# Macaron block: moving value copies, bias adds and low parts off VectorE, and projections in halves between the row maxima

### What is the reference?

```python
x = x + 0.5 * ffn(layernorm(x))
x = x + attn(layernorm(x))
x = x + 0.5 * ffn(layernorm(x))

# attn: 4 batches, 16 heads of 8 features, 512 tokens
aperture   = sigmoid(x @ Wa + ba)
expression = sigmoid(x @ We + be)
inner, outer, v = heads(x @ Wi), heads(x @ Wo), heads(x @ Wv)
a = softmax(inner @ outer.T / sqrt(8))
a = a * aperture[..., :, None] * expression[..., None, :]
a = a / (a.sum(-1) + 1e-8)
out = rotated(a @ v) @ Wout
```

### What was edited?

- ScalarE copies values and gates out of their banks (`copy_vae`); GpSimd adds the two gate biases in place, for 12 tiles and then for 4 (`bias_and_one`), and the exponentials of the gates are taken in the same two pieces.
- For batches 2 and 3 TensorE adds the product of the negated identity and the high part to the projection's bank (`subtract_hi`), and ScalarE copies what is left as the low part (`copy_qk_lo`). VectorE keeps the low parts of batches 0 and 1, the first of them one batch earlier in its order.
- The projections of batches 1 to 3 stand in halves between the maxima of steps 0 and 1; the one of queries and keys of batch 1 comes ahead of batch 2's transposes.
- Nine products of zeros (`keep_busy`) stand at the first projection.

```diff
@@ sync
-                sp.wait_ge(hi_stored[0][qk], 16)
-                sp.wait_ge(lo_stored[0][qk], 16)
+                sp.wait_ge(parts_stored[0][qk], 32)
@@ gpsimd
-            pool.wait_ge(gate_exp_ready, 1)
-            nc.gpsimd.tensor_scalar(gate_one, gate_exp, 1.0, None, ALU.add).then_inc(gate_one_ready, 1)
+            def bias_and_one(n, tiles):
+
+                pool.wait_ge(vae_ready, 2 * (B - 1) + 2 * n)
+                gates = vae[:, tiles, D:]
+                bias = bias_row[:].unsqueeze(1).broadcast_to([P, tiles.stop - tiles.start, 2 * H])
+                nc.gpsimd.tensor_tensor(gates, gates, bias, ALU.add).then_inc(bias_added, 1)
+                pool.wait_ge(gate_exp_ready, n + 1)
+                nc.gpsimd.tensor_scalar(gate_one[:, tiles], gate_exp[:, tiles], 1.0, None, ALU.add).then_inc(gate_one_ready, 1)
+
+            bias_and_one(0, slice(0, T - C))
+            bias_and_one(1, slice(T - C, T))
@@ scalar
+            def copy_qk_lo(b):
+
+                for qk in range(2):
+                    act.wait_ge(hi_subtracted, 2 * (b - 2) + qk + 1)
+                    act.wait_ge(parts_stored[b % 2][qk], 32 * (b // 2))
+                    nc.scalar.copy(part_lo[:, b % 2, qk, :], ps[:, 4 + qk, :]).then_inc(qk_lo_ready, 1)
+
+            def copy_vae(b):
+                for w in range(2):
+                    n = 2 * b + w
+                    act.wait_ge(vae_projected, n + 1)
+                    nc.scalar.copy(vae[:, 2 * n:2 * n + 2, :], ps[:, 6 + w, 0:2 * (D + 2 * H)].rearrange("p (t f) -> p t f", t=2)
+                                   ).then_inc(vae_ready, 1)
             root(1, 3)
             copy_qk_hi(1)
+            copy_vae(0)
             copy_xnT(1, 3)
             copy_qk_hi(2)
+            copy_qk_lo(2)
+            copy_vae(1)
+            copy_vae(2)
+            gate_exps(0, slice(0, T - C))
             copy_qk_hi(3)
+            copy_qk_lo(3)
             copy_max_rows(0, 0)
-            act.wait_ge(vae_ready, T // 2)
-            nc.scalar.activation(gate_exp, vae[:, :, D:], ACT.Exp, scale=-1.0).then_inc(gate_exp_ready, 1)
+            copy_vae(3)
+            gate_exps(1, slice(T - C, T))
@@ vector
-                if b == B - 2:
+                if b == B - 3:
                     split_qk_lo(0)
             norm_apply(1, B - 1, steps)
-            dve.wait_ge(attention_consts, 1)
-            add_bias(0)
             split_qk_lo(1)
-            add_bias(1)
-            split_qk_lo(2)
-            add_bias(2)
             take_maxima(0, range(MAX_UNITS))
-            split_qk_lo(3)
             take_maxima(1, range(MAX_UNITS // 2))
-            add_bias(3)
-            take_maxima(1, range(MAX_UNITS // 2, MAX_UNITS))
             dve.wait_ge(gate_one_ready, 1)
             nc.vector.reciprocal(expression[:, 0:C], gate_one[:, 0:C, H:]).then_inc(gates_ready, 1)
+            take_maxima(1, range(MAX_UNITS // 2, MAX_UNITS))
+            dve.wait_ge(gate_one_ready, 2)
@@ tensor
+            def subtract_hi(b):
+
+                if b == 2:
+                    pe.wait_ge(minus_made, 1)
+                for qk in range(2):
+                    pe.wait_ge(qk_hi_ready, 2 * b + qk + 1)
+                    nc.tensor.matmul(ps[:, 4 + qk, :], minus_ident[:], part_hi[:, b % 2, qk, :], start=False, stop=True,
+                                     skip_group_check=True).then_inc(hi_subtracted, 1)
+            def keep_busy(bank, count):
+
+                for _ in range(count):
+                    nc.tensor.matmul(ps[:, bank, :], zeros[:, 0:P], zeros[:], start=True, stop=True)
+
+            keep_busy(3, 6)
             turn_xn(1, 0)
+            keep_busy(3, 3)
             project_qk(0)
             turn_xn(1, 1)
+            project_qk(1)
             turn_xn(1, 2)
             project_vae(0)
-            project_qk(1)
-            project_vae(1)
             turn_xn(1, 3)
             project_qk(2)
-            project_vae(2)
@@ tensor, the maxima of steps 0 and 1
             first_maxima(0, range(RING))
+            subtract_hi(2)
+            first_maxima(0, range(3, 5))
+            project_vae(1, (0,))
+            first_maxima(0, range(5, 7))
+            project_vae(1, (1,))
+            first_maxima(0, range(7, 9))
+            project_vae(2, (0,))
+            first_maxima(0, range(9, 11))
+            project_vae(2, (1,))
+            first_maxima(0, range(11, 13))
             project_qk(3)
-            first_maxima(0, range(RING, MAX_UNITS))
+            first_maxima(0, range(13, MAX_UNITS))
+            subtract_hi(3)
             pe.wait_ge(vae_ready, 2 * 3)
             turn_max(0, 0, None)
-            first_maxima(1, range(MAX_UNITS // 2))
-            project_vae(3)
-            first_maxima(1, range(MAX_UNITS // 2, MAX_UNITS))
+            first_maxima(1, range(3))
+            project_vae(3, (0,))
+            first_maxima(1, range(3, 5))
+            project_vae(3, (1,))
+            first_maxima(1, range(5, MAX_UNITS))
```

More of the change, by code:

```diff
@@ L83, in macaron_block @@
         earlier = sb("earlier", [P, P], F16)
+        minus_ident = sb("minus_ident", [P, P], F32R)
         ones = sb("ones", [P, P], F16)
@@ L89, in macaron_block @@
         wvae_sb = sb("wvae_sb", [P, D + 2 * H])
-        bias_row = sb("bias_row", [P, D + 2 * H])
+        bias_row = sb("bias_row", [P, 2 * H])
         wout_sb = sb("wout_sb", [P, D])
@@ L223, in macaron_block @@
         qk_projected, qk_hi_ready, qk_lo_ready = sem("qk_projected"), sem("qk_hi_ready"), sem("qk_lo_ready")
-        hi_stored, lo_stored = ([by(2, f"{name}_stored{u}_") for u in range(2)] for name in ("hi", "lo"))
-        vae_projected, vae_ready = sem("vae_projected"), sem("vae_ready")
+        parts_stored = [by(2, f"parts_stored{u}_") for u in range(2)]
+        hi_subtracted, minus_made = sem("hi_subtracted"), sem("minus_made")
+        vae_projected, vae_ready, bias_added = sem("vae_projected"), sem("vae_ready"), sem("bias_added")
         gate_exp_ready, gate_one_ready, gates_ready = sem("gate_exp_ready"), sem("gate_one_ready"), sem("gates_ready")
@@ L307, in _ @@
                              (wvae_sb[:, D + H:], We), (wout_sb[:], Wout),
-                             (bias_row[:, D:D + H], ba.rearrange("(a h) -> a h", a=1).broadcast_to([P, H])),
-                             (bias_row[:, D + H:], be.rearrange("(a h) -> a h", a=1).broadcast_to([P, H]))):
+                             (bias_row[:, 0:H], ba.rearrange("(a h) -> a h", a=1).broadcast_to([P, H])),
+                             (bias_row[:, H:], be.rearrange("(a h) -> a h", a=1).broadcast_to([P, H]))):
                 sp.dma_start(dst, src).then_inc(attn_weights_loaded, 16)
@@ L328, in store_parts @@
             def store_parts(b):
-                for half, (parts, ready, stored) in enumerate(((part_hi, qk_hi_ready, hi_stored), (part_lo, qk_lo_ready, lo_stored))):
+                for half, (parts, ready) in enumerate(((part_hi, qk_hi_ready), (part_lo, qk_lo_ready))):
                     for qk in range(2):
@@ L334, in store_parts @@
                         sp.dma_start(twice.rearrange("n r t -> r n t"),
-                                     parts[:, b % 2, qk, :].bitcast(F32).unsqueeze(1).broadcast_to([P, 2, S])).then_inc(stored[b % 2][qk], 16)
+                                     parts[:, b % 2, qk, :].bitcast(F32).unsqueeze(1).broadcast_to([P, 2, S])).then_inc(parts_stored[b % 2][qk], 16)
             def load_stacks(b, g):
@@ L371, in _ @@
                 for qk in range(2):
-                    sp.wait_ge(hi_stored[u][qk], 16 * B // 2)
-                    sp.wait_ge(lo_stored[u][qk], 16 * B // 2)
+                    sp.wait_ge(parts_stored[u][qk], 32 * B // 2)
             with sp.Fori(0, B - 1) as b:
@@ L418, in attention_constants @@
             def attention_constants():
-                nc.gpsimd.memset(bias_row[:, 0:D], 0.0).then_inc(pool_consts, 1)
+                nc.gpsimd.tensor_scalar(minus_ident[:], ident[:], -1.0, None, ALU.mult).then_inc(minus_made, 1)
                 nc.gpsimd.memset(v_ext[:], 0.0).then_inc(pool_consts, 1)
-                pool.wait_ge(pool_consts, 4)
+                pool.wait_ge(pool_consts, 3)
                 nc.gpsimd.memset(v_ext[:, :, :, :, DH + 1:DH + 2], 1.0).then_inc(attention_consts, 1)
@@ L472, in _ @@
             pool.wait_ge(attention_consts, 1)
-            pool.wait_ge(gate_exp_ready, 1)
-            nc.gpsimd.tensor_scalar(gate_one, gate_exp, 1.0, None, ALU.add).then_inc(gate_one_ready, 1)
-            pool.wait_ge(gate_one_ready, 1)
+            def bias_and_one(n, tiles):
[5 more added lines that the diff above has]
+                nc.gpsimd.tensor_scalar(gate_one[:, tiles], gate_exp[:, tiles], 1.0, None, ALU.add).then_inc(gate_one_ready, 1)
+            pool.wait_ge(attn_weights_loaded, 16 * 8)
+            bias_and_one(0, slice(0, T - C))
+            bias_and_one(1, slice(T - C, T))
+            pool.wait_ge(gate_one_ready, 2)
```

(19 more changed lines are left out.)

### Where does the old version spend its time?

One profiled execution on the slowest core, in us unless ns is written; L12 is line 12 of the kernel. 1 busy time (PEld: TensorE's weight loads), 2 busy tenths in 40 slices (PEclk: granted clock), 3 DMA queues, 4 the chain that ended last, 5 costly groups with the idle time before them and its releaser, 6 DMA issues.

```text
span 471.1 us, 7748 instructions
## 1 busy us (share of the span) xinstructions
PE 400.4 (85%) x2220; PEld 214.9 (46%) x2220; DVE 382.7 (81%) x875; ACT 233.9 (50%) x441; POOL 56.2 (12%) x105
## 2 busy tenths in 40 slices
PE   3606999999888999999999999999988049999995
PEld 2503456776453543333333333333436015567764
DVE  6598967789889888988999899987545889767883
ACT  3400443342532167777777777778873005343322
POOL 2720002212000210000000000000004600021210
PEclk9999999999897579999999999999997559999999
DMA  6200011223077811111111111100200000112103
GB/s 169 59 0 1 0 35 38 65 67 89 28 276 233 324 36 46 53 52 51 47 51 53 52 44 52 45 1 3 68 1 0 0 1 1 35 33 67 44 24 90
DMA packets 25768, 27.49 MB, mean 58 GB/s; under 512 B 3920, under 2 KB 17488, under 8 KB 25680
## 3 DMA queue, kind: packets, MB, share of 16 engines
q1 hardware_dynamic: 25744, 27.20, 18.7%
HBM read 17.08 MB, written 9.98 MB: 57 GB/s over the span
## 4 chain that ended last, share of the span: by engine, by line
PE 79%; DVE 13%; ACT 4%; issue 2%; DMA 1%; DVEq 0%; ACTq 0%
PE ps L1211 14%; PE ps L1221 13%; PE ps L1196 7%; PE ps L1040 6%; PE ps L1078 6%; PE ps L1061 3%; PE ps L1063 3%; PE ps L1062 3%; DVE heads_out L739 3%; PE ps L1093 3%; PE ps L1094 3%; DVE values L736 3%; ACT probs L630 2%; PE ps L1003 2%; DVE neg_max L849 2%
## 5 line engine op out<-in xcount | busy, mean ns | idle before, releaser
L849 DVE TENSOR_REDUCE neg_max<-ps 128x1 f32<-128x512 f32 x256 | 160.8, 680 | 14.0 <-PE ps L1196 13.9
L630 ACT ACTIVATE probs<-ps 128x512 f32<-128x512 f32 x256 | 137.2, 602 | 42.4 <-PE ps L1211 41.2
L1196 PE MATMUL ps<-stacks 63*128 63x512 f32 x256 | 106.3, 498 | 1.5 <-DVE neg_max L849 1.1
L1211 PE MATMUL ps<-stacks 64*128 64x512 f32 x256 | 94.9, 461 | 4.7 <-ACT probs L630 4.6
L1211 PEld LDWEIGHTS ps<-stacks 64*128 64x128 f32 x256 | 41.1, 188 | 75.8 <-ACT probs L630 65.1
L1221 PE MATMUL ps<-probs,v_ext 128*32 128x512 f32 x512 | 69.0, 612 | 0.0
L1196 PEld LDWEIGHTS ps<-stacks 63*128 63x128 f32 x256 | 43.9, 196 | 18.2 <-DVE neg_max L849 13.9
L540 ACT CAST stacks<-ps 128x512 fp32r<-128x512 f32 x32 | 17.2, 590 | 66.9 <-PE ps L1040 66.9
L779 DVE TENSOR_TENSOR probs<-slot_row,slot 128x512 f16<-128x512 f16 x64 | 39.2, 686 | 0.1
L459 POOL TENSOR_TENSOR w_lo<-w_gu,w_hi 128x512 fp32r<-128x512 f32 x16 | 20.3, 1276 | 143.1 <-ACT w_hi L525 143.1
L804 DVE TENSOR_TENSOR vae_and_gates<-heads_out,ps 128x512 f32<-128x512 f32 x32 | 21.7, 687 | 16.9 <-ACT heads_out L548 9.0
(11 more groups left out here) (157 smaller groups left out, 531.8 us busy)
## 6 DMA issues: line engine op xcount, KB each, us to landing
stacks<-parts_dram SPq DMA_DIRECT2D x64, 128.0 KB, 2.4
parts_dram<-part_hi SPq DMA_DIRECT2D x8, 512.0 KB, 3.5
parts_dram<-part_lo SPq DMA_DIRECT2D x8, 512.0 KB, 5.2
w_gu<-in_L_ffn_Wg_dram SPq DMA_DIRECT2D x16, 128.0 KB, 2.1
w_gu<-in_L_ffn_Wu_dram SPq DMA_DIRECT2D x16, 128.0 KB, 2.2
wd_sb<-in_L_ffn_Wd_dram SPq DMA_DIRECT2D x16, 128.0 KB, 2.2
x<-in_L_attn_x_dram SPq DMA_DIRECT2D x4, 256.0 KB, 3.5
stacks<-k_rows_dram SPq DMA_DIRECT2D x2, 512.0 KB, 6.8
```

The lines of the kernel that those rows point to most:

```text
L630: nc.scalar.activation(probs[:, u // HG, u % HG, :], ps[:, RING + ring_bank(step, u), :], ACT.Exp, scale=SCORE_SCALE).then_inc(probs_ready, 1)
L849: nc.vector.tensor_reduce(neg_max[:, g, col, qt:qt + 1], ps[:, ring_bank(step, u), :], AX.X, ALU.max, negate=True).then_inc(max_taken, 1)
L1196: nc.tensor.matmul(ps[:, ring_bank(step, u), :], q_stack[rows, g, pp, chunk(qt)], k_stack[rows, g, pp, :], start=True, stop=True).then_inc ...
L1211: nc.tensor.matmul(ps[:, RING + ring_bank(step, u), :], k_stack[rows, g, pp, chunk(c)], q_stack[rows, g, pp, :], start=True, stop=True).th ...
```

### How long did it take before?

| quantity | value |
|---|---|
| median of 3 runs | 474.01 us (473.26 to 474.25) |
| profiled execution, its own time | 472.87 us |
| span of its trace | 471.1 us |
| TensorE busy | 400.4 us (85%) |
| VectorE busy | 382.7 us (81%) |
| ScalarE busy | 233.9 us (50%) |
| GpSimd busy | 56.2 us (12%) |

### What did the forecast say?

The prediction took VectorE to bound the stretch between the expert layer and attention. Savings of 3.3 us at the first maximum and 2.1 us inside the maxima summed to 5.4 us, giving 468.6 us, range 466.0 to 471.8 us.

### Faster or slower?

Change in run time: -0.48%.

| quantity | before | after |
|---|---|---|
| median of 20 runs | 473.18 us (472.47 to 474.45) | 470.97 us (469.47 to 472.91) |
| ratio, 95% interval | | 0.9952 (0.9941 to 0.9962) |
| profiled execution, its own time | 472.87 us | 469.78 us |
| span of its trace | 471.1 us | 468.1 us |
| TensorE, VectorE busy | 400.4, 382.7 us | 397.8, 376.4 us |

The kernel became 2.2 us faster by the medians. In the two profiled executions the spans differ by 3.0 us, and all of it is there when attention begins: the first score (the first product of a step) starts at 163.22 us before and at 160.22 us after, and both traces have 307.9 us left from there. The profiled execution of after is one of its faster ones; the 20 runs spread over 3.4 us, those of before over 2.0 us. A ratio leaves out runs that took over 1.5% more than the fastest of the same kernel.

The account below looks back on a forecast made before the run.

Parts of the forecast that it names:

- What bounds the stage: Between expert layer and first attention step: VectorE, busy nearly without a gap, sets the pace, with ScalarE mostly idle.
- The first maximum: Ahead of the maxima: low part (1.3 us) and six adds (2.7 us) go, 0.7 us subtracted; near 137.9 us, 3.3 us sooner.
- The maxima: Inside the maxima: 3.7 us lost before; 1.2 us left for batch 3's high part, 0.4 us for the reciprocal; 2.1 us saved.
- The clock ahead of the maxima: TensorE waits for batch 1's xnT, clock falls to 0.50, inserted projections take twice their time: 7 us cost, 475.5 us; slower 0.05.
- The zeros: At the slow query projections (second pair 1.91 us): may give back part, but VectorE's norms run beside them, so nothing counted.

### Why was the prediction wrong?

The forecast was 468.6 us, 5.4 us less than the 474.01 us known then; measured were 470.97 us, 2.2 us less than the 473.18 us of before in the same series. The direction was right, and so was what bounds the stage in the kernel before. The step that failed is that nearly every microsecond taken off VectorE would come out of the stage: two terms of the sum were too large, because TensorE's order and a DMA chain stand close behind VectorE, and a risk that was named as the way to a loss acts in part.

- **What bounds the stage.** It was said that VectorE, busy nearly without a gap between the expert layer and attention, sets the pace, and that its relief shortens the stage. For the kernel before that holds, and its relief is the main cause of the gain: in the profiles the first score of attention (the first product of a step) starts 3.0 us sooner, and what follows is as long as before (307.9 us; in other variants with the same steps 307.0 to 308.8 us). The gain has two halves: the first of the 32 row maxima starts 1.79 us sooner, and the stretch from it to the first score is 1.21 us shorter. The first half is read from the traces alone, as no run put the bias adds ahead of the maxima back. For the second there is a run: with the copies of batch 3's values back on VectorE among the maxima of step 1, and their projection in one piece again, the kernel took 472.05 us (ratio 0.9982), 1.1 us more by the medians and some 1.4 us by the ratios.
- **The first maximum, the step that failed most.** It was put near 137.9 us; it came at 139.38 us (0.3 us of it is a later start of the stage). VectorE was free for it at about 137.0 us, sooner than forecast, and then stood 2.36 us. About 2.0 us of this is TensorE's order, which the forecast left out: the projection of batch 2's queries and keys needs the banks that VectorE's last low part frees, stands ahead of the first products for the maxima, and ran from 136.57 us to about 138.5 us; the maximum starts 0.5 us behind the start of its product. In before VectorE had bias adds and low parts to do in that time. In three variants whose stack came in time VectorE waited 1.96 or 1.97 us all the same. The other 0.35 us is the stack, which the forecast took for granted because the low part of batch 0 comes earlier. The low part was 3 us sooner, but the four stores of batch 0 now run back to back until 134.57 us, and four issues and a landing of 2.21 us follow, so that the stack was there at 138.63 us. The two bounds lie so close that taking one away uncovers the other. When a wait on ScalarE ahead of that point was taken away, VectorE and TensorE were ready 0.8 us sooner, the idle time grew from 2.36 to 3.25 us and the first maximum did not move (139.46 us); when the loads of the stack were then issued sooner, it moved by 0.84 us, to 138.62 us, and 2.32 us of idle time were left.
- **The maxima.** It was reckoned that 3.7 us were lost among them before and 1.6 us would be after, 2.1 us saved. 1.21 us were saved. The forecast looked for the loss at the high part of batch 3, late on ScalarE; the trace shows the subtraction done before VectorE ends its sixteenth maximum. One loss is the pair of projections of batch 3's queries and keys, which stands whole between the maxima; only those of values and gates are halved. It takes 1.91 us on TensorE, and the next product 0.5 us more, against three banks that VectorE empties in 1.9 us, and as TensorE had been busy without a gap since 139 us, the banks were not all full when it began: 1.13 us idle. The other is the transposition of step 0's maxima, which waits for the sixteenth and stands ahead of step 1's products (0.88 us). That second wait was there before as well, hidden under VectorE's low part of batch 3 (1.28 us): taking this work away saved about 0.4 us. With the pair parted by two maxima and the transposition behind three maxima of step 1, the stretch was 0.94 us shorter and the kernel took 470.28 us (ratio 0.9937, an interval that overlaps the changed kernel's), with the same work on every engine.
- **The clock among the maxima.** The forecast gave it no part in the gain, and it may have one. From 148 to 156 us the granted clock was 0.50 in before and 1.00 in after. In before the eight products of batch 3's values took 2.50 us, VectorE waited 1.25 us in three pieces for them and for the product behind them, and eight such products took 1.25 us at 1.00. In a variant whose clock was 0.50 from 154 us on, VectorE met another 0.78 us of waits. No run parts this from the relief of VectorE, so how much of the 1.21 us is the clock stays open.
- **The clock ahead of the maxima.** A fall of TensorE's clock there was named as the strongest way to a loss, 7 us (its 475.5 us should read 475.6). Its cause is real. The change put the low part of batch 0 (1.47 us) ahead of batch 2's statistics on VectorE; ScalarE waits for those with a square root that stands ahead of the copy of batch 1's transposes, and TensorE does nothing for about 3 us. Of five profiled executions with that pause the granted clock held at 1.00 behind it in one, that of the changed kernel, and fell to 0.50 to 0.53 from 132 to 134 us in four, of variants that are the same up to there but for the products of zeros, which one of them lacks. In one of these the first maximum came 1.2 us later. With the copy moved ahead of the square root the pause was 0.73 us, and the clock held in both profiles. The Trainium skill, in "TensorE: Matmul & The Clock Gate", section "HAM oscillation — how this bites in real kernels", tells of matmul bursts that start at the low clock after the array has waited for data. Four of the five traces agree with it, and the changed kernel's does not. Losses near the forecast's size came in some executions only: 477.3 to 477.6 us, 6.5 us above the changed kernel's median, in five of twelve runs with the low parts of batches 2 and 3 back on VectorE, and 477.43 us in one of twelve with only the copy moved.
- **The zeros.** Nothing was counted for the products of zeros at the first projection, and without them the kernel took 470.72 us (0.9954): right within the spread. Why the first two projections took 1.57 and 1.91 us in before, and 1.12 and 1.02 us in this variant, which has no zeros either, is open.

The sum in the profiled executions: 5.4 us forecast, less 1.5 us at the first maximum, less 0.9 us among the maxima, makes the 3.0 us of the spans. The median gained 2.2 us; the 0.8 us between is the spread of the changed kernel's runs (469.5 to 472.9 us). A falling clock fits it in size, and the mean granted clock of each run goes with its time: 0.956 in four runs of 469.5 to 469.9 us, 0.942 to 0.946 in seven of 471.3 to 472.9 us, while the nine others, at 0.951 or 0.952, lie from 469.8 to 471.9 us. But none of the longer executions of the changed kernel was profiled, and with ScalarE's order mended the spread was not smaller. So where the clock falls in those runs stays open.

### What carries over to other kernels?

When work is taken off the engine that sets the pace, ask at each place where it stood what comes next to end the wait: here a projection on TensorE and a DMA chain, 0.35 us apart, stood 2.4 us behind at one place and a transposition 0.9 us behind at another, so 6.3 us less work gave 3.0 us in the profile. Work that is slid between the products of a ring of banks is free only up to what the ring covers, here 1.9 us if all three banks are full, and that at the clock which TensorE is really granted: in a run at 0.50 the pair of projections took 3.7 us and VectorE stood 3.11 us. And an operation moved forward in one engine's order can hold back a third engine through the program order of a second.

### What was not expected of the hardware?

- The same instructions with the same pause ahead got different clocks: after 3 us without a product TensorE had 1.00 in one execution and 0.52 in another, and the pair of projections behind the pause took 2.0 or 3.5 us. The Trainium skill says in "TensorE: Matmul & The Clock Gate", section "What's actually happening", that the number of matmuls at the low clock differs from run to run of the same kernel. Here it differed behind a pause in the middle of a kernel. With the low parts of batches 2 and 3 back on VectorE twelve runs lie between 470.3 and 477.6 us, with a mean granted clock of 0.951 to 0.956 in the five fastest and 0.931 to 0.935 in the five slowest; only one of the slowest was profiled.
- Four stores of 512 KB in one row kept the DMA engines full at about 380 GB/s for 5 us (129 to 134 us); data that was ready 3 us sooner was stored and loadable only 1.3 us sooner.
